# Shared second layer by token, results first, and two groups of products ahead of their step's chunk

### What does this kernel compute?

```python
x = x + ga * causal_mean(layernorm(x) * (1 + ca) + sa)      # 2 x 2048 tokens, 128 channels
h = layernorm(x) * (1 + cb) + sb
scores = softmax(h @ gate_weight.T).T                       # 8 experts x 4096 tokens
vals, idx = top_k(scores.reshape(-1), 8192)                 # over all experts and tokens
y = einsum(gelu(h @ W1[e] + b1[e]), W2[e]) + b2[e]          # 128 -> 512 -> 128, for the chosen pairs
shared = gelu(h @ Ws1 + bs1) @ Ws2 + bs2                    # every token
x = x + gb * (sum_e gate * y + shared)                      # gb: one row of 128 per half (n = 0, 1)
```

### What does the change do?

The shared second layer is computed with tokens on the partitions of its result: each chunk's one 512-wide product becomes four 128x128 products with the gelu's output as weights, so the transposes of `close` on TensorE go. The factor gb is multiplied into the second-layer weights (WSG) on GpSimd, which also adds gb times the bias (GBB) to X2, block by block. ScalarE copies the bank without scale and bias. `ye` goes ahead of its step's gelu on ScalarE, `yt` ahead of its step's `down` on TensorE. The ties' sums (K_CUM) and the first list's products (K_IDX) go ahead of their step's `up`; the scan behind the masks waits for one product group, not two.

```diff
+AHEAD_OF_UP = (H0 + K_CUM, H0 + K_IDX)
 # SyncE
+            eng.dma_start(BSR[:, :], bs2.partition_broadcast(P)).then_inc(M["ld_bs"], 16)
 # ScalarE
             def finish_shared(b):
                 eng.wait_ge(M["pe_dn"], NC * (b + 1))
                 if b >= TR:
-                    eng.wait_ge(M["pe_out"], b - TR + 1)
-                eng.activation(TMP[:, b % TR, :], YB[b % 2][:, :], ACT.Identity, bias=GBS[:, n:n + 1],
-                               scale=GBV[:, n:n + 1]).then_inc(M["a_sh"], 1)
+                    eng.wait_ge(M["v_out"], b - TR + 1)
+                eng.activation(TMP[:, b % TR, :], YB[b % 2][:, :], ACT.Copy).then_inc(M["a_sh"], 1)
...
             for s in range(NSTEP):
+                v, c = unit_step(s)
+                if c == 2 and 0 < v < ALONE:
+                    ye(v - 1)
                 g = on_step(s)
...
-                    if c == 2 and 0 < v < ALONE:
-                        ye(v - 1)
 # VectorE
             def close(b):
-                eng.wait_ge(M["pe_out"], b + 1)
-                eng.wait_ge(M["v_x2"], b + 1)
+                eng.wait_ge(M["a_sh"], b + 1)
+                eng.wait_ge(M["g_xb"], b + 1)
...
-                eng.tensor_tensor(SHO[:, b % 2, :], RB[1][:, :], X2[:, b, :], ALU.add).then_inc(M["v_out"], 1)
+                eng.tensor_tensor(SHO[:, b % 2, :], TMP[:, b % TR, :], X2[:, b, :], ALU.add).then_inc(M["v_out"], 1)
...
-                    eng.wait_ge(M["pe_tie"], 2)
+                    eng.wait_ge(M["pe_tie"], 1)
                     eng.wait_ge(M["v_zero"], 3)
                     eng.tensor_tensor_scan(CX[:, 1:257], ones, bank[:, 256:512], 0.0, ALU.mult,
                                            ALU.add).then_inc(M["v_tie"], 1)
+                    eng.wait_ge(M["pe_tie"], 2)
 # GpSimd, behind its last constant (PADM) and ahead of the gathers
+            eng.wait_ge(M["a_gbc"], 1)
+            eng.wait_ge(M["ld_ws"], 32)
+            for n in range(2):
+                eng.tensor_tensor(WSG[:, n, :, :], WS[:, F:2 * F].rearrange("p (c d) -> p c d", c=NC),
+                                  GBC[:, n, :].unsqueeze(1).to_broadcast([P, NC, D]), ALU.mult).then_inc(M["g_wsg"], 1)
+            eng.wait_ge(M["ld_bs"], 16)
+            eng.tensor_tensor(GBB[:, :, :], GBC[:, :, :], BSR[:, :].unsqueeze(1).to_broadcast([P, 2, D]),
+                              ALU.mult).then_inc(M["g_gbb"], 1)
+            eng.wait_ge(M["g_gbb"], 1)
+            eng.wait_ge(M["a_xn2"], NB - 1)
+            eng.wait_ge(M["v_xn2"], 1)
+            for b in range(NB):
+                rows = X2[:, b, :].rearrange("p (t c) -> p t c", t=NT)
+                eng.tensor_tensor(rows, rows, GBB[:, b // 4, :].unsqueeze(1).to_broadcast([P, NT, P]),
+                                  ALU.add).then_inc(M["g_xb"], 1)
 # TensorE, down(g)
                 if u < NB:
-                    eng.wait_ge(M["ld_ws"], 32)
+                    eng.wait_ge(M["g_wsg"], u // 4 + 1)
...
+                if u < NB:
+                    for t in range(NT):
+                        m = eng.matmul(bank[:, t * P:(t + 1) * P], HF[:, g % RING, t * P:(t + 1) * P],
+                                       WSG[:, u // 4, c, :], start=c == 0 and t == 0,
+                                       stop=c == NC - 1 and t == NT - 1)
+                    m.then_inc(M["pe_dn"], 1)
+                    return
 # TensorE, the steps
-            def close(b):
-                eng.wait_ge(M["a_sh"], b + 1)
...
-                transposes(RB[1], lambda t: TMP[:, b % TR, t * P:(t + 1) * P]).then_inc(M["pe_out"], 1)
...
                 g = on_step(s)
+                if 2 * s in AHEAD_OF_UP:
+                    half_step(2 * s)
                 if g is not None and g >= 2:
                     with when(eng, g // NC - NB, used):
                         up(g)
-                half_step(2 * s)
+                if 2 * s not in AHEAD_OF_UP:
+                    half_step(2 * s)
...
-                if s in CLOSE_AT:
-                    close(CLOSE_AT[s])
...
+                    if c == 2 and 0 < v < ALONE:
+                        yt(v - 1)
                     g = on_step(s - LAG)
                     if g is not None and g >= GS0:
                         with when(eng, g // NC - NB, used):
                             down(g)
-                    if c == 2 and 0 < v < ALONE:
-                        yt(v - 1)
```

More of the change, by code:

```diff
@@ L77 @@
 ld_wu0 ld_wu1 ld_wu2 ld_wu3 ld_xg0 ld_xg1 ld_xg2 ld_xg3 ld_xg4 ld_xg5 ld_xg6 ld_xg7 ld_xg8 ld_xg9
-st_gb st_z st_ht0 st_ht1 st_ht2 st_sc st_out0 st_out1 st_sc0 st_sc1
-pe_inv pe_few pe_cols pe_mod pe_gbc pe_cbr pe_t1 pe_t3 pe_t4 pe_t6 pe_lg pe_up pe_dn pe_out pe_sum pe_tie pe_cum pe_dq
+ld_bs st_gb st_z st_ht0 st_ht1 st_ht2 st_sc st_out0 st_out1 st_sc0 st_sc1
+pe_inv pe_few pe_cols pe_mod pe_gbc pe_cbr pe_t1 pe_t3 pe_t4 pe_t6 pe_lg pe_up pe_dn pe_sum pe_tie pe_cum pe_dq
 pe_idx pe_xt pe_yt pe_stc
@@ L83 @@
 v_ds v_dq v_stc v_two v_flip v_eid v_oh v_used v_hm v_idx v_ix v_gread v_cb1 v_cb2 v_gt v_yo v_zero
-g_one g_xc g_tr g_four g_cnt g_flip g_half g_zero g_ve1 g_nm1 g_pw1 g_sc1 g_rs1 g_ve2 g_nm2 g_pw2 g_rs2""".split()
+g_one g_xc g_tr g_four g_cnt g_flip g_half g_zero g_ve1 g_nm1 g_pw1 g_sc1 g_rs1 g_ve2 g_nm2 g_pw2 g_rs2 g_wsg
+g_gbb g_xb""".split()
 def listed(v, s):
@@ L166, in adaln_moe @@
         GBC = sb("GBC", [P, 2, D])
+        WSG = sb("WSG", [P, 2, NC, D])
+        BSR, GBB = sb("BSR", [P, D]), sb("GBB", [P, 2, D])
         IROW = TMP[0:1, 1, :]
@@ L178, in adaln_moe @@
         OP = SM[:, 26:30].rearrange("p (h k) -> p h k", h=2)
-        CA, CB, GBS = SM[:, 30:32], SM[:, 32:34], SM[:, 34:36]
+        CA, CB = SM[:, 30:32], SM[:, 32:34]
         NHALF = SM[:, 36:40]
         KR, EXPT = SM[:, 40:41], SM[:, 41:42]
-        C1, SB2, GBV = OP[:, 1, :], MODv[:, 1, 0:2], GG[:, 1, :]
+        C1, SB2 = OP[:, 1, :], MODv[:, 1, 0:2]
         ST = sb("ST", [P, 2, NB, NT, 6])
@@ L243, in down_weights @@
             u, c = g // NC, g % NC
-            w = WS if u < NB else WU[:, (u - NB) % WR, :]
-            return w[:, F + c * P:F + (c + 1) * P]
+            return WU[:, (u - NB) % WR, F + c * P:F + (c + 1) * P]
         def sync(eng):
@@ L373, in affine2 @@
                 eng.wait_ge(M["pe_t4"], b + 1)
-                eng.wait_ge(M["v_mod"], 9)
+                eng.wait_ge(M["v_mod"], 8)
+                eng.wait_ge(M["v_cols"], 1)
                 eng.activation(H2F[:, b * BLK:(b + 1) * BLK], bank[:, :], ACT.Identity, bias=SB2[:, n:n + 1],
@@ L442, in finish_shared @@
             def finish_shared(b):
-                n = b // 4
                 eng.wait_ge(M["pe_dn"], NC * (b + 1))
                 if b >= TR:
-                    eng.wait_ge(M["pe_out"], b - TR + 1)
-                eng.activation(TMP[:, b % TR, :], YB[b % 2][:, :], ACT.Identity, bias=GBS[:, n:n + 1],
-                               scale=GBV[:, n:n + 1]).then_inc(M["a_sh"], 1)
+                    eng.wait_ge(M["v_out"], b - TR + 1)
+                eng.activation(TMP[:, b % TR, :], YB[b % 2][:, :], ACT.Copy).then_inc(M["a_sh"], 1)
             def copy_x(v):
@@ L485, in scalar @@
                     copy_x(0)
-                v, c = unit_step(s)
                 if v >= 0:
-                    if c == 2 and 0 < v < ALONE:
-                        ye(v - 1)
                     if c == 2 and v + 1 < ALONE:
@@ L587, in columns @@
                 eng.tensor_copy(COL[:, :], LG[:, 0:53]).then_inc(M["v_cols"], 1)
-                eng.wait_ge(M["v_cols"], 1)
-                eng.tensor_scalar(GBS, GG[:, 1, :], B2[:, 8:9], None, ALU.mult).then_inc(M["v_mod"], 1)
             def softmax(part, half):
```

### What did one profiled run look like?

One profiled execution on the slowest core, in us unless ns is written; L12 is line 12 of the kernel. 1 busy time (PEld: TensorE's weight loads), 2 busy tenths in 40 slices (PEclk: granted clock), 3 DMA queues, 4 the chain that ended last, 5 costly groups with the idle time before them and its releaser, 6 DMA issues.

```text
span 345.0 us, 4607 instructions
## 1 busy us (share of the span) xinstructions
PE 275.4 (80%) x1039; PEld 141.1 (41%) x1039; DVE 151.7 (44%) x766; ACT 141.3 (41%) x237; POOL 217.7 (63%) x243
## 2 busy tenths in 40 slices
PE   5879777999989998999999998999949198597200
PEld 1747763443445544444444444444323043233000
DVE  2899864567677777244444444421111201101100
ACT  4668975354334434344344434344313033234000
POOL 4657850000027777677688888878888878787760
PEclk9999995899999999999999999999978779789855
DMA  6928420131035986545565566555554533343231
GB/s 198 307 82 215 122 64 0 30 67 12 0 76 145 273 241 173 171 83 99 107 114 103 111 121 119 116 116 98 111 118 58 117 60 51 78 70 46 27 29 11
DMA packets 49774, 35.70 MB, mean 103 GB/s; under 512 B 7816, under 2 KB 44495, under 8 KB 49744
## 3 DMA queue, kind: packets, MB, share of 16 engines
q0 software_dynamic: 13824, 14.46, 25.6%
q1 hardware_dynamic: 35794, 20.86, 21.7%
q10 hardware_dynamic: 126, 0.04, 0.0%
HBM read 23.40 MB, written 11.94 MB: 102 GB/s over the span
## 4 chain that ended last, share of the span: by engine, by line
PE 37%; POOL 22%; issue 14%; DVE 11%; DMA 6%; ACT 5%; DVEq 1%; POOLq 1%; SPq 0%; ACTq 0%
POOL out_dram L982 18%; PE Y L1156 11%; PE U L1124 8%; DMA out_dram<-YO,IDXB 4%; POOL R L970 4%; PE R1b L1013 4%; PE U L1130 3%; DVE GJ L789 3%; DVE YO L838 2%; PE R L1225 2%; PE Y L1055 2%; DMA XW<-in_L_attn_x_dram 2%; ACT YE L464 2%; PE R L1013 2%; DVE HM L763 1%
## 5 line engine op out<-in xcount | busy, mean ns | idle before, releaser
L982 POOL DMA_INDIRECT out_dram<-YO,IDXB x72 | 113.6, 1578 | 31.1 <-issue 20.7
L970 POOL DMA_INDIRECT R<-rows_scratch,IDXB x72 | 70.3, 976 | 71.5 <-DVE IDXB L804 49.9
L1130 PE MATMUL U<-XT,XW 128*128 128x512 f32 x144 | 78.9, 644 | 4.4 <-issue 4.4
L439 ACT ACTIVATE HF<-U,CB 128x512 f32<-128x512 f32 x72 | 49.5, 687 | 73.4 <-PE U L1130 73.4
L838 DVE SCALAR_TENSOR_TENSOR YO<-R1b,GT,R 128x128 f32<-128x128 f32 x72 | 20.3, 344 | 118.9 <-PE R1b L1013 81.3
L1156 PE MATMUL Y<-HF,XW 128*128 128x512 f32 x144 | 72.1, 596 | 0.0
L1130 PEld LDWEIGHTS U<-XT,XW 128*128 128x128 f32 x144 | 27.6, 205 | 34.5 <-issue 30.9
L1156 PEld LDWEIGHTS Y<-HF,XW 128*128 128x128 f32 x144 | 26.7, 192 | 29.5 <-issue 29.5
L439 ACT ACTIVATE HF<-U,COL 128x512 f32<-128x512 f32 x32 | 21.9, 687 | 34.9 <-PE U L1124 34.8
L1124 PE MATMUL U<-H2F,WS 128*128 128x512 f32 x64 | 36.2, 648 | 0.0
L1156 PE MATMUL Y<-HF,WS 128*128 128x512 f32 x64 | 34.8, 626 | 0.0
(11 more groups left out here) (178 smaller groups left out, 334.7 us busy)
## 6 DMA issues: line engine op xcount, KB each, us to landing
XW<-in_L_ffn_W_dram SPq DMA_DIRECT2D x36, 256.0 KB, 3.2
XW<-in_L_attn_x_dram SPq DMA_DIRECT2D x8, 256.0 KB, 6.1
rows_scratch<-GBC SPq DMA_DIRECT2D x2, 1024.0 KB, 8.1
rows_scratch<-HT SPq DMA_DIRECT2D x8, 256.0 KB, 2.4
out_dram<-SHO SPq DMA_DIRECT2D x8, 256.0 KB, 3.1
R<-rows_scratch,IDXB POOLq DMA_INDIRECT x72, 2.9
out_dram<-YO,IDXB POOLq DMA_INDIRECT x72, 3.3
INV<-in_inv_dram SPq DMA_DIRECT2D x3, 256.0 KB, 5.2
```

The costliest lines, as they stand in the source:

```text
L439: eng.activation(HF[:, g % RING, :], UB[g % 2][:, :], ACT.Gelu_apprx_tanh, bias=bias).then_inc(M["a_gelu"], 1)
L970: eng.indirect_dma_start(XG[:, v % XR, s, :], None, rows_dram, bass.IndirectOffsetOnAxis(ap=IDXB[:, v, s:s + 1], axis=0)).then_inc(M[f"ld_ ...
L982: eng.indirect_dma_start(out, bass.IndirectOffsetOnAxis(ap=IDXB[:, v, s:s + 1], axis=0), YO[:, v % 2, s, :], None, compute_op=ALU.add).the ...
L1130: eng.matmul(bank[:, :], WU[:, v % WR, c * P:(c + 1) * P], XT[:, v % 2, :], start=True, stop=True).then_inc(M["pe_up"], 1)
```

### How long did it take before?

| | |
|---|---|
| median of 3 runs | 345.22 us (344.41 to 346.31) |
| the profiled execution's own time | 347.14 us |
| its span in the trace | 345.0 us |
| mean granted TensorE clock | 0.922 |
| busy: TensorE, VectorE, ScalarE, GpSimd | 275.4, 151.7, 141.3, 217.7 us |
| indirect gathers on GpSimd (L970) | x72, mean 976 ns |
| indirect scatters on GpSimd (L982) | x72, mean 1578 ns |
| chain that ended last | PE 37%, POOL 22%, issue 14%, DVE 11%, DMA 6%, ACT 5% |

### What did the forecast say?

GpSimd was taken to bound the kernel once the first token list is ready. From 345.2 us, 1.4 gained at unit 0's result and 0.2 lost at the gathers' start gave 344.0 us, range 342.0 to 346.2.

### Faster or slower?

Slower: a run takes 1.6% more time than it did.

The changed kernel takes 350.66 us (349.04 to 352.46, ten runs) against 345.06 us for the kernel before (343.85 to 346.78, ten runs): a ratio of 1.0157, 95% interval 1.0126 to 1.0188. It is slower by 5.6 us.

What follows compares the result with a forecast made beforehand.

Steps and rivals of the forecast that it cites:

- GpSimd bounds the kernel from the first gather on, and two times matter, its start and unit 0's result: GpSimd behind the first token list: 38 gathers from 100.65 us nearly without a gap, one wait, for unit 0's YO at 147.49.
- The wait of 1.67 us for unit 0's result goes, 1.4 us gained: GpSimd ahead of the first scatter: the 1.67 us wait shrinks to a 0.30 us issue gap, gaining 1.4 us.
- By-token products cost what the wide one did: Second layer on TensorE: by-token products should take 0.89 us against 0.86 to 0.97 before.
- The start of the gathers loses 0.2 us to the new order: TensorE ahead of the first gather: transposes slip about 0.4 us, the first list's earlier products win back half; 0.2 us lost.
- GpSimd's new passes, some 11 at 1.27 us, fit in its idle time: GpSimd ahead of the gathers: some 11 new passes of 1.27 us fit in its 49.90 us of idle time.
- Of over 4 us of earlier result, 1.4 us is gained and the rest is slack: Unit 0's result: about 3.5 us from removed transposes, 0.7 or more from YE ahead of a gelu; only 1.4 us counts.
- The way to slower: GpSimd's passes delay the first gather by 2.5 us, 346.3 us: Before the gathers: GpSimd passes overlap VectorE's softmax and counts, by-token products stretch the search; no chance of its own given.

### Why was the prediction wrong?

The main cause: the change made VectorE and GpSimd stop each other (without the GpSimd adds and with `close` reading PSUM the changed kernel took 346.35 us, not 350.66, 4.3 of the 5.6 us lost), and its earlier results moved the weight loads onto the ends of the scatters (with only the loads made to wait longer it took 347.26 us, 3.4 less). The two were taken one at a time and overlap: of the 4.3 us the traces place 2.6 ahead of the first scatter, the rest behind it, where the landings stand. And the change also brings something: the kernel before with only `ye` and `yt` moved ahead and the loads made to wait longer was 2.0 us faster than the kernel before.

- *GpSimd bounds the kernel from the first gather on, and two times matter, its start and unit 0's result.* Held, but for a count: 36 gathers stand ahead of the first scatter and not 38. Every cost found shows as a later first gather, longer gathers, or gaps between scatters.
- *The wait of 1.67 us for unit 0's result goes, 1.4 us gained.* The wait went: unit 0's YO starts at 143.74 us (146.08 before), though the search ended 1.4 us later, and the gap is the usual 0.30 us. The gain did not last: with only `ye` and `yt` moved ahead the kernel before took 347.53 us, 2.7 more and not 1.4 less.
- *By-token products cost what the wide one did.* Held: 0.89 us for four. Ten bits of the search late in it take 10.23 us and not 10.05, which is 0.04 us a step.
- *The start of the gathers loses 0.2 us to the new order.* Held: from the last step of the search to the first gather 10.77 us, before 10.62.
- *GpSimd's new passes, some 11 at 1.27 us, fit in its idle time.* This is the step that failed first. They did fit there, from 50.54 to 63.78 us at the forecast length, but idle time on GpSimd is not free for VectorE. Passes of 0.16 to 0.33 us took 0.53 to 1.33 us, on the path to the search, and the first gather came 1.55 us late. Without the adds they took 0.15 to 0.32 us again, and the first gather came 1.1 us sooner (102.01 and 100.89 us, both with `close` reading PSUM). The Trainium skill, page "SBUF — State Buffer", section "Who interferes with whom", says that a VectorE instruction with two SBUF inputs contends with a GpSimd instruction that reads SBUF; the trace agrees, in that two-input passes grew and the one-input count kept its 0.48 us; but a one-input pass of 128x30 int32 grew too, from 0.17 to 1.22 us.
- *`close` was not priced.* Its sum read PSUM and X2 before and two SBUF tiles after. The pass itself took 0.69 us in both, so VectorE shows nothing; the price is on the other engine, five gathers that start inside the pass take 1.29 to 1.32 us instead of 0.95, some 1.8 us. With `close` on PSUM they were gone and the kernel took 348.15 us, 2.5 less.
- *Of over 4 us of earlier result, 1.4 us is gained and the rest is slack.* This failed too. The rest was not idle slack. Not only unit 0's result came earlier: each unit's round on TensorE became shorter, 8.4 us from YO to YO where it was 9.4 (8.4 too with only `ye` and `yt` moved ahead), so TensorE ran ahead until YO had no free buffer (VectorE waited 67.5 us for scatters to land, before 37.7). From then on its rounds were tied to GpSimd's, and of the eight weight loads from 187 to 251 us four came within 1 us behind the start of a fourth scatter. Such scatters landed after 4.2 to 5.3 us and not 3.2, and the next scatter waits for that. In the kernel before, TensorE's round of 9.4 us and GpSimd's of 10.2 us drifted past each other until about 230 us. With the loads made to wait longer, the changed kernel took 347.26 us instead of 350.66. The Trainium skill, page "DMA: Bandwidth & Descriptors", section "Issuing engines are not separate DMA queues", has DMAs of every issuing engine interleave on the same 16 DMA engines; the landing times agree with that.
- *The way to slower: GpSimd's passes delay the first gather by 2.5 us, 346.3 us.* The overlap was named and came true, without the reason why it costs anything, and priced as the only way and as unlikely. The first gather came 1.55 us later, and the gathers and the landings gave the rest.

A last point is the trace whose rows the sum used: its execution was 2 us longer than the median of before. No second trace of before shows where these 2 us lay, so one pair of traces can't be read to a microsecond.

### What carries over to other kernels?

Before moving elementwise work to an engine that stands idle, list what the other one of VectorE and GpSimd runs in that stretch with SBUF inputs, two of them above all, and price the stop on both sides: here passes of 0.3 us became 1.3 us long, and a sum that changed its input from PSUM to SBUF lengthened another engine's gathers without becoming longer itself. Before making a producer faster ahead of a bound engine, ask what else its progress releases: here it was the weight loads, and one more wait on them turned a loss of 2.7 us (`ye` and `yt` alone moved ahead) into a gain of 2.0 us.

### What did the runs show of the hardware?

- Beside a 128x512 float32 sum on VectorE with both inputs in SBUF (0.69 us), a gather that started inside it took 1.29 to 1.32 us, one that had started before it 0.95. Where one input came from PSUM, gathers that started inside it took 0.94 to 0.95 us.
- A scatter whose last part was issued within about a microsecond of a 512 KB pair of weight loads landed 4.2 to 5.6 us after its start where a chain shows it, otherwise mostly after 3.2. The load is not the only reason: one landing took 4.44 us with the nearest load 4.8 us away.
- TensorE's granted clock was 0.50 (its 1.2 GHz level) from 54 to 58 us in six of the eight traces, after it had stood partly idle, and 0.61 and 0.64 in two of them; the two have the earliest first gathers of all, 99.83 and 99.43 us, 0.8 us or more ahead of what the edits explain.
